# Attention set-up in a two-layer perceiver kernel: stacking and mask copies on two queues, latent projection ahead of the query rotation, row copies shared differently

**Profiler page.** One profiled execution on the slowest core, in us unless ns is written; L12 is line 12 of the kernel. 1 busy time (PEld: TensorE's weight loads), 2 busy tenths in 40 slices (PEclk: granted clock), 3 DMA queues, 4 the chain that ended last, 5 costly groups with the idle time before them and its releaser, 6 DMA issues. The chain is left out here.

```text
span 2215.0 us, 62661 instructions
## 1 busy us (share of the span) xinstructions
PE 1961.9 (89%) x27120; PEld 1200.7 (54%) x27120; DVE 1446.3 (65%) x2472; ACT 1271.1 (57%) x1799; POOL 208.9 (9%) x183
## 2 busy tenths in 40 slices
PE   8899999999898686999699999999999996668888
PEld 5577777777654443333355665655666653344333
DVE  3676777777535775555478878878788873376444
ACT  3476777777633452222278777787777775254222
POOL 4000000000201411111000000000000000040000
PEclk8899999999998578999799999999999998867999
DMA  3544454554101200111644545445545430210110
GB/s 136 119 126 124 129 134 130 131 134 122 40 0 29 30 2 20 39 35 31 133 76 85 90 91 92 84 93 93 94 86 89 92 47 1 39 22 1 38 29 29
DMA packets 63919, 161.46 MB, mean 73 GB/s; under 512 B 21796, under 2 KB 26020, under 8 KB 63268
## 3 DMA queue, kind: packets, MB, share of 16 engines
q1 hardware_dynamic: 63652, 157.53, 33.5%
HBM read 68.13 MB, written 1.05 MB: 31 GB/s over the span
## 5 line engine op out<-in xcount | busy, mean ns | idle before, releaser
L593 ACT ACTIVATE Pb<-ps 128x1024 f32<-128x1024 f32 (+2 forms) x640 | 633.7, 1001 | 207.8 <-PE ps L542 159.9
L647 DVE TENSOR_REDUCE MX<-ps 128x2 f32<-128x804 f32 (+1 forms) x386 | 368.6, 985 | 68.6 <-PE ps L509 67.5
L562 PE MATMUL ps<-Pb,V 128*17 128x64 f32 (+1 forms) x13312 | 360.6, 248 | 9.7 <-issue 4.5
L649 DVE TENSOR_REDUCE MX<-ps 128x1 f32<-128x402 f32 (+1 forms) x512 | 277.9, 570 | 108.9 <-PE ps L513 100.6
L562 PEld LDWEIGHTS ps<-Pb,V 128*17 128x17 f32 (+1 forms) x13312 | 256.3, 97 | 97.3 <-issue 64.6
L509 PE MATMUL ps<-KST,QW 50*128 50x402 bf16 (+1 forms) x1024 | 177.3, 342 | 31.3 <-ACT V L612 17.3
L542 PE MATMUL ps<-QW,KST 50*128 50x128 bf16 (+1 forms) x3328 | 166.0, 220 | 29.7 <-ACT Pb L593 29.2
L493 PE MATMUL ps<-W,CT 128*128 128x128 f32 (+1 forms) x1144 | 169.2, 287 | 0.0
L513 PE MATMUL ps<-KST,QW 96*128 96x402 bf16 (+1 forms) x512 | 155.7, 343 | 8.9 <-issue 4.9
L542 PEld LDWEIGHTS ps<-QW,KST 50*128 50x128 bf16 (+1 forms) x3328 | 101.5, 96 | 113.3 <-ACT Pb L593 83.5
L485 PE MATMUL ps<-CT,W 128*128 128x402 f32 (+1 forms) x352 | 146.2, 541 | 13.5 <-DMA CT<-ctxT 11.9
(11 more groups left out here) (239 smaller groups left out, 2759.9 us busy)
## 6 DMA issues: line engine op xcount, KB each, us to landing
CT<-ctxT SPq DMA_DIRECT2D x44, 800.5 KB, 4.8
KST<-HL SPq DMA_DIRECT2D x320, 100.1 KB, 3.0
KST<-C SPq DMA_DIRECT2D x320, 100.1 KB, 3.0
ABO<-ctxT SPq DMA_DIRECT2D x10, 800.5 KB, 5.1
T<-ctxT SPq DMA_DIRECT2D x10, 800.5 KB, 4.4
KST<-HL SPq DMA_DIRECT2D x128, 50.0 KB, 2.7
KST<-C SPq DMA_DIRECT2D x128, 50.0 KB, 2.7
CT<-experts SPq DMA_DIRECT2D x32, 192.0 KB, 2.3
```

Of the source, the lines that this page charges most:

```text
L562: mm = nc.tensor.matmul(ps[32 * quad:32 * quad + m, SUM, oc:oc + nh * S], V[0:n, b % 2, tile, v0:v0 + m], Pb[0:n, buffer(b, x), ti * att.W ...
L593: nc.scalar.activation(Pb[0:n, buffer(b, x), 0:banks * 512].rearrange("p (a c) -> p a c", a=banks), score_banks(b, x)[0:n, 0:banks, :], AC ...
L647: nc.vector.reduce_max(MX[:, b % 2, 2 * j:2 * j + 2], work(job)[:, :, 0:n], AX.X).then_inc(freed["dve"], 1)
L649: nc.vector.reduce_max(MX[:, b % 2, j:j + 1], work(job)[:, 0:n], AX.X).then_inc(freed["dve"], 1)
```

**Starting point.**

| | value |
|---|---|
| median of 3 runs | 2218.91 us (2211.12 to 2220.21) |
| profiled execution, own time | 2216.74 us |
| profiled execution, span | 2215.0 us |
| mean granted TensorE clock | 0.929 |
| PE busy | 1961.9 us, 89% |
| VectorE busy | 1446.3 us, 65% |
| ScalarE busy | 1271.1 us, 57% |
| GpSimd busy | 208.9 us, 9% |
| one stacking DMA on SyncE's queue | 0.59 to 0.78 us from the start of its issue to the next |
| the two row copies of VectorE in a pair | 1.31 us together |
| the two row copies of ScalarE in a pair | 1.07 us together |

**Task.**

```python
# layer 0: cross-attention to the context, 8 heads
qh = (x @ wq.T + bq); kh = (memory @ wk.T + bk); vh = (memory @ wv.T + bv)
a = softmax(einsum('bhnd,bhmd->bhnm', qh, kh) / sqrt(d))
...
# layer 0: self-attention, 16 heads of 8, latent keys and rotary embedding, masked by pages of 32 tokens
q = rope(x @ wq)
c_kv = x @ w_down                 # 128 -> 64, the latent
k = rope(c_kv @ wk_up); v = c_kv @ wv_up
...
# layer 1: cross-attention, 16 heads; then self-attention, 16 heads, over the 16 tokens of each
# item that a small scorer (x -> relu -> sigmoid) ranks highest
imp = sigmoid(relu(x @ Ws1 + bs1) @ Ws2 + bs2); mask = top-16 of imp per item
```

**Change tried.** Stacking of queries in the first cross-attention, of queries in the second, of keys in both self-attentions: half of the DMAs are issued by ScalarE instead of SyncE. Of the 16 mask copies of the second self-attention, SyncE issues 4 and ScalarE 12. In the first self-attention the latent is computed before the query rotation, and the key rotation has its own sum buffer. In the second, the key projection writes the other four PSUM banks and waits for the scorer instead of for the query's low parts. GpSimd sets the ones of V before it waits for the stacked queries. In the self-attention loop, both row copies of the first item of a pair go to ScalarE, so that it does three of four.

```diff
--- before.py
+++ after.py
@@ -359,25 +359,26 @@
                     dve_scale(c)
             return out_s, n + 1
 
-        def split_rows(role, eng, call, done, stacked, kind):
+        def split_rows(role, eng, call, done, stacked, kind, by_act):
...
             stacked_s = sem(f"stacked_{kind}")
-            if role == "sp":
+            if role in ("sp", "act"):
                 eng.wait_ge(done[0], done[1] + NC - 1)
-                for g in range(4):
+                for g in by_act if role == "act" else [g for g in range(4) if g not in by_act]:
                     for p, part in enumerate((0, 0, 1)):
                         eng.dma_start(stacked[32 * p:32 * p + 32, g, :],
                                       HLQ[32 * g:32 * g + 32, part, :]).then_inc(stacked_s, 16)
             return stacked_s, (call + 1) * 12 * 16
 
-        def split_halves(role, eng, call, done, stacked, kind):
+        def split_halves(role, eng, call, done, stacked, kind, by_act=()):
 
 
             stacked_s = sem(f"halves_{kind}")
             parts, order = (HLQ, (0, 0, 1)) if kind == "q" else (HL, (0, 1, 0))
-            if role == "sp":
+            if role == "sp" or role == "act" and by_act:
                 eng.wait_ge(done[0], done[1] + NC - 1)
-                for g in range(4):
+                for g in by_act if role == "act" else [g for g in range(4) if g not in by_act]:
                     for h in range(2):
                         row, c0 = 64 * h, 32 * g + 16 * h
                         if kind == "q":
@@ -388,21 +389,21 @@
                         eng.dma_start(stacked[row + 34:row + 50, g, :], parts[c0:c0 + 16, order[2], :]).then_inc(stacked_s, 16)
             return stacked_s, (call + 1) * 16 * 16
 
-        def project_split(role, eng, call, weights, bname, ready, parts):
+        def project_split(role, eng, call, weights, bname, ready, parts, bank=lo_bank):
...
                 if role == "pe":
                     eng.wait_ge(ready[0], ready[1] + c)
-                    nc.tensor.matmul(lo_bank(c), weights, ck(T, c), start=True, stop=True).then_inc(pe_s, 1)
+                    nc.tensor.matmul(bank(c), weights, ck(T, c), start=True, stop=True).then_inc(pe_s, 1)
                 if role == "act":
                     eng.wait_ge(pe_s, n + c + 1)
-                    nc.scalar.activation(ck(parts[:, 0, :], c), lo_bank(c), ACT.Identity,
+                    nc.scalar.activation(ck(parts[:, 0, :], c), bank(c), ACT.Identity,
                                          bias=bias(bname)).then_inc(hi_s, 1)
                 if role == "dve":
                     eng.wait_ge(hi_s, n + c + 1)
-                    nc.vector.scalar_tensor_tensor(ck(parts[:, 1, :], c), lo_bank(c), bias(bname), ck(parts[:, 0, :], c),
+                    nc.vector.scalar_tensor_tensor(ck(parts[:, 1, :], c), bank(c), bias(bname), ck(parts[:, 0, :], c),
                                                    ALU.add, ALU.subtract).then_inc(lo_s, 1)
             return lo_s, n + 1
 
@@ -794,7 +795,6 @@
                         if kind == "H" and b + 2 < B:
                             dve_keys_low(b + 2, j)
             if role == "pool":
-                eng.wait_ge(*inputs_ready)
                 eng.wait_ge(sem("ones_set"), 2 + past)
                 for u in range(2):
                     if u:
@@ -802,6 +802,7 @@
                     nc.gpsimd.memset(V[:, u, :, 0:att.NV].rearrange("p t (h e) -> p t h e", h=att.H)[:, :, :, att.d],
                                      1.0).then_inc(vones, 1)
                 eng.wait_ge(vones, 2 * past + 2)
+                eng.wait_ge(*inputs_ready)
                 pool_queries(0)
                 pool_queries(1)
                 for b in range(B):
@@ -842,9 +843,10 @@
                 if job[1] < pairs:
                     owner.append(job)
                     filled_at[job] = len(owner)
-                    for by, n in emptied_by[job[0]].items():
+                    by_job = {"act": 2} if job[0] == "R" and job[2] == 0 else emptied_by[job[0]]
+                    for by, n in by_job.items():
                         count[by] += n
-                    emptied_at[job] = {by: count[by] for by in emptied_by[job[0]]}
+                    emptied_at[job] = {by: count[by] for by in by_job}
 
             def work(job):
                 return ps[:, 4 + (filled_at[job] - 1) % 4, :]
@@ -901,7 +903,7 @@
 
             def pe_scores(p):
                 for u in range(2):
-                    for by in ("act", "dve"):
+                    for by in emptied_at[("R", p, u)]:
                         eng.wait_ge(*emptied(("R", p, u), by))
                 if before + p:
                     eng.wait_ge(exps, before + p)
@@ -942,8 +944,9 @@
             def act_shift_rows(p):
                 for u in range(2):
                     eng.wait_ge(*filled_with(("R", p, u)))
-                    nc.scalar.activation(queries(p, u)[32:34, :], work(("R", p, u))[32:34, :], ACT.Copy
-                                         ).then_inc(freed["act"], 1)
+                    for row in (32, 96) if u == 0 else (32,):
+                        nc.scalar.activation(queries(p, u)[row:row + 2, :], work(("R", p, u))[row:row + 2, :], ACT.Copy
+                                             ).then_inc(freed["act"], 1)
 
             def act_output(p):
                 eng.wait_ge(pv, before + p + 1)
@@ -979,9 +982,8 @@
                                                ALU.mult, ALU.subtract).then_inc(negm, 1)
 
             def dve_shift_rows(p):
-                for u in range(2):
-                    eng.wait_ge(*filled_with(("R", p, u)))
-                    nc.vector.tensor_copy(queries(p, u)[96:98, :], work(("R", p, u))[96:98, :]).then_inc(freed["dve"], 1)
+                eng.wait_ge(*filled_with(("R", p, 1)))
+                nc.vector.tensor_copy(queries(p, 1)[96:98, :], work(("R", p, 1))[96:98, :]).then_inc(freed["dve"], 1)
 
 
 
@@ -1274,7 +1276,7 @@
                     nc.vector.tensor_tensor(ck(X, c), ck(X, c), ck(T, c), ALU.add).then_inc(s, 1)
             return s, 1
 
-        def rotary(role, eng, call, wname, rows, srcT, ready, parts):
+        def rotary(role, eng, call, wname, rows, srcT, ready, parts, sums):
 
             s = {k: sem(f"rot_{k}") for k in ("pe", "cos", "sin", "rot", "hi", "lo")}
             n = call * NC
@@ -1283,6 +1285,8 @@
             for c in range(NC):
                 if role == "pe":
                     eng.wait_ge(ready[0], ready[1] + c)
+                    if call:
+                        eng.wait_ge(s["sin"], n - NC + c + 1)
                     nc.tensor.matmul(lo_bank(c), w(wname, 0, D, rows=rows), srcT[0:rows, c * CH:(c + 1) * CH],
                                      start=True, stop=True)
                     nc.tensor.matmul(hi_bank(c), w(wname, D, 2 * D, rows=rows), srcT[0:rows, c * CH:(c + 1) * CH],
@@ -1291,9 +1295,7 @@
                     def tab(k):
                         return W[:, o + k * S:o + (k + 1) * S].unsqueeze(1).broadcast_to([128, nb, S])
                     eng.wait_ge(s["pe"], n + c + 1)
-                    if call:
-                        eng.wait_ge(s["lo"], c + 1)
-                    nc.vector.tensor_tensor(ck(A, c).rearrange("p (b q) -> p b q", b=nb),
+                    nc.vector.tensor_tensor(ck(sums, c).rearrange("p (b q) -> p b q", b=nb),
                                             lo_bank(c).rearrange("p (b q) -> p b q", b=nb), tab(0), ALU.mult
                                             ).then_inc(s["cos"], 1)
                     nc.vector.tensor_tensor(ck(Bt, c).rearrange("p (b q) -> p b q", b=nb),
@@ -1301,13 +1303,13 @@
                                             ).then_inc(s["sin"], 1)
                     eng.wait_ge(s["cos"], n + c + 1)
                     eng.wait_ge(s["sin"], n + c + 1)
-                    nc.vector.tensor_tensor(ck(A, c), ck(A, c), ck(Bt, c), ALU.add).then_inc(s["rot"], 1)
+                    nc.vector.tensor_tensor(ck(sums, c), ck(sums, c), ck(Bt, c), ALU.add).then_inc(s["rot"], 1)
                 if role == "act":
                     eng.wait_ge(s["rot"], n + c + 1)
-                    nc.scalar.activation(ck(parts[:, 0, :], c), ck(A, c), ACT.Copy).then_inc(s["hi"], 1)
+                    nc.scalar.activation(ck(parts[:, 0, :], c), ck(sums, c), ACT.Copy).then_inc(s["hi"], 1)
                 if role == "pool":
                     eng.wait_ge(s["hi"], n + c + 1)
-                    nc.gpsimd.tensor_tensor(ck(parts[:, 1, :], c), ck(A, c), ck(parts[:, 0, :], c),
+                    nc.gpsimd.tensor_tensor(ck(parts[:, 1, :], c), ck(sums, c), ck(parts[:, 0, :], c),
                                             ALU.subtract).then_inc(s["lo"], 1)
             return s["lo"], n + 1
 
@@ -1661,6 +1663,16 @@
                         sp_tree(sweep, tree, tree % SLOTS)
             return s["out"], 1
 
+        def mask_dmas(role, eng, queue, rows):
+
+
+            if role == queue:
```

(34 more changed lines are left out.)

**Predicted.** TensorE was seen as busy 89% of the span, but waiting on one queue's copies in the attention set-ups. Terms 7 + 7.5 + 6.5 + 2 + 7 = 30 us off 2218.9 gave 2189 us, range 2176 to 2204.

**Effect.** The kernel now needs 1.5% less time.

The changed kernel took 2182.76 us (median of 4 runs, 2176.0 to 2184.92), the kernel before 2215.01 us (4 runs, 2206.98 to 2220.21). The ratio is 0.9846, 95% interval 0.9813 to 0.9879. The prediction said 2189 us, 2176 to 2204.

The account below looks back on a forecast made before the run.

Parts of the forecast that it names:

- both loops: Both self-attention loops: one 0.65 us copy to ScalarE takes 0.25 of 4.25 us off a pair, 3 + 4 us.
- first self-attention, latent first: First self-attention set-up: query rotation starts some 3.5 us later, keys are ready some 7 us earlier; counted as 7 us.
- second self-attention, masks off the queue: Second self-attention set-up: twelve of sixteen mask copies leave the query stacking's queue, key projection waits less; about 7.5 us.
- second queue for the stacking: Stacking in the attention set-ups: about half of the possible saving, 1.5 + 2 + 3 us, 6.5 in all.
- memset ahead of the wait: Both cross-attentions: moving the memset off the queries' path gives 1 us in the second and about 1 in the first.
- ScalarE has room: Self-attention loops: ScalarE, busy 7.21 of 12 us, can take one more row copy of 0.65 us.
- the doubt: Stacking: doubtful that two queues halve it, since one already keeps the DMA engines 0.92 busy at 138 GB/s.
- The path named for a slower end: ScalarE, issuing 4 to 5 us, delays cross-attention copies and bounds low-clock pairs; second queue gains nothing: 2226 us, slower 0.02.

**Why the prediction was right in sum, and where it was off.**

The changed kernel took 2182.76 us where 2189 was predicted, 32 us less than before where 30 was. The largest single cause is the self-attention loop: giving ScalarE both row copies of the first item of a pair, with nothing else changed, made the kernel 0.8% faster (ratio 0.992, 0.9893 to 0.9948) and the two loops 14.0 us shorter. The rest are the set-ups, 17.5 us in four stretches.

That the sum came so near is partly luck: the loops gave 7.7 us more than was counted, the set-ups 5.5 us less.

| term | predicted | measured |
|---|---|---|
| both loops | 7 | 14.7 (alone 14.0) |
| first self-attention, latent first | 7 | 5.3 |
| second self-attention, masks off the queue | 7.5 | 6.6 (alone 6.8) |
| second queue for the stacking | 6.5 | 3.5 (alone 0.6 in the set-ups) |
| memset ahead of the wait | 2 | 2.1 |
| sum, before rounding | 30 | 32.1 |

The measured values of the set-up terms are the stretches of the kernel before less those of the changed kernel with all stacking on one queue; for the second queue, the latter less the changed kernel. The loops are measured with an uncertainty of about 2 us, since loops with the same code differed by up to 2.4 us between profiles. No run changed the memset alone; its value is what is left in the two cross-attentions.

**The loops: the mechanism was right, the size was half.** The prediction took the idle time shown in front of TensorE's maxima, 0.26 us, off a pair of 4.25 us and held that TensorE then bounds it near 4.0 us at the low clock. It bounds it at 3.73 us. The idle time shown is what is left behind the end of the matmul before; while the maxima waited for the bank, the short values matmul ran with nothing beside it. With the bank free, values and maxima start 0.01 us apart and overlap, which gives another 0.26 us. Distances between starts show it, the idle time doesn't.

The other omission was the clock: the forecast counted most pairs at the low one. In the changed kernel the first loop began at 0.50 (1.2 GHz) with TensorE busy 9.00 of 9.00 us, and then the clock stood at 1.00 (2.4 GHz). With the loop part alone it was the same, TensorE busy 13.00 of 13.00 us and then 0.90 and 1.00. The kernel before ran its first loop at 0.50 up to 796 us, in pairs of 4.24 to 4.25 us, and only four pairs of its second loop, at 1.00, took 3.85 to 3.87 us, with VectorE without idle time at both clocks. In the changed kernel pairs at 1.00 took 3.24 us, still with VectorE without idle time, and then 3.38 us, set by ScalarE.

An estimate of the shares in the first loop, from the distances between the score matmuls: at 0.50 throughout, the change would have taken 6.1 us off the first twelve distances, and the eight of them that ran at 1.00 took off 3.5 us more. The last three lost 1.8 us, since ScalarE takes its 3.38 us there too (before 3.72, 2.61 and 2.02 us). Together that is 7.8 us; the loop was 8.0 us shorter.

With the other item's copy moved instead, TensorE was busy 11.9 to 12.5 of 13 us, the clock stayed at 0.50 throughout the first loop, and that loop showed no gain (69.13 us, before 69.01); in the second loop it reached 1.00 in a stretch with TensorE busy 9.83 of 13 us. So what brings the clock up isn't settled here: no run changed it by itself. What is shown is what it is worth in the changed kernel: 3.73 us a pair at the one level, 3.24 to 3.38 at the other.

The prediction's "ScalarE has room" held at the low clock (busy 7.92 of 9.00 us) and not at the full one: there it is busy 13.54 of 14.00 us and sets the pair of 3.38 us. No run moved a further copy to it.

**Which copy is moved matters, not only how much.** VectorE at 11.49 of 12 us looked like a plain shortage of VectorE. Moving the second item's copy takes as much off VectorE, and leaves it idle, yet the kernel took 0.998 of the time before (0.9955 to 1.0005), where the first item's copy gave 0.992 (0.9893 to 0.9948). The bank that the maxima need next is the first item's: TensorE again waited 0.27 us behind VectorE's copy from it, and a pair took 4.17 us at the low clock, against 4.25 before and 3.73. At the full clock the load alone gave part of it: 3.56 us a pair, against 3.85 before and 3.24 to 3.38. The Trainium skill, "Perfetto Trace Analysis", section "Optimizing Scalar/DVE Operations", says that with a saturated VectorE, moving some work to ScalarE may make sense. This case agrees, but puts the order of the buffers before the load.

**The second queue: the doubt was right, half of it was still too much.** The prediction counted only half of what two queues could save, 6.5 us, because one queue kept the DMA engines 0.92 busy. Over ten microseconds of the first self-attention's key stacking, one queue moved 140 GB/s at a DMA share of 0.94 (722 to 732 us of the kernel before), two moved 185 GB/s at 0.93 (704 to 714 us), so a share near 0.9 didn't mean that no more could be moved. But the last copy also landed later after its issue: first maxima 3.8 us behind the last issue's end instead of 2.5. Put into the kernel before by itself, the second queue gave a ratio of 0.9991 (0.9968 to 1.0013). In the second cross-attention it even costs 0.6 us, for the queries land 0.8 us later and ScalarE is held in issuing. The Trainium skill, "DMA: Bandwidth & Descriptors", section "Issuing engines are not separate DMA queues", says that DMAs from several engines run on the same 16 DMA engines and that this saves only sequencer time. By the landings this case mostly agrees, 3.5 us in all; the rate of 140 and then 185 GB/s for copies of 64 and 128 KB shows that one queue hadn't filled them.

**The latent first: too much by 1.7 us.** The keys' parts were ready 6.5 us earlier in the set-up (30.1 us into it, before 36.6), nearly the 7 us of the forecast, but the query copies start 3.8 us later and the keys' copies queue behind them. The prediction counted the earlier keys and left out that the queue, which had been empty from 711.6 to 720.8 us, would be full, so that the first key copy was issued 1.2 us after the keys' parts were ready: with this part alone the set-up was 5.3 us shorter.

**The masks** came in at 6.6 us of 7.5: put into the kernel before alone, they let the stacking start 7.4 us earlier, and the small mask copies slowed it by 0.7 us. The key projection moved up with them didn't add to it, as in its old order the keys' parts were ready some 4.7 us before their copies' turn. **The memset** gave 0.95 and 1.11 us, as forecast. The path named for a slower end was ScalarE held in issuing, and then the limit of the pairs at the low clock. ScalarE was held, 8.63 us where 4 to 5 were named, and the second cross-attention lost 0.6 us by the second queue. The limit of the pairs it became only at the full clock, at 3.38 us, below the 3.85 of before.

**What to carry to other kernels.**

When an engine is busy for nearly all of a loop, ask which buffer its slowest release holds, and move that piece of work: here the same load off VectorE was worth 14 us for one item's copy and 4.7 us for the other's. Read a loop's gain from distances between starts, not from idle time before an instruction, and work the loop out at both clock levels: here TensorE limited it at the low one, VectorE and then ScalarE at the full one. A second queue for copies that already followed one another without a gap was worth 3.5 us here, and in one of four places it cost; twelve issues taken off the queue were worth nearly their full issue time, 6.8 of 7.4 us.

**What the runs showed of the hardware.**

- Two queues issuing at once: an issue lasted up to 1.53 us in the changed kernel and up to 2.23 us with the second queue alone, on one queue 0.58 to 0.81; the rate over ten microseconds rose from 140 to 185 GB/s at DMA shares of 0.94 and 0.93; and a set of 16 query copies of 1.5 MB landed 0.8 us later than from one queue.
- Small copies are not free beside large ones: 12 mask copies of 4 KB on one queue made 32 stacking copies on the other 0.7 us longer (24.14 to 24.81 us).
- The granted clock stayed at 0.50 for nearly all of the first loop before (734 to 796 us), with TensorE busy 12.2 of 13 us; in the changed kernel it was 1.00 from 20 us into that loop, behind a stretch with TensorE busy 9.00 of 9.00 us. The second loop of the kernel before rose to 1.00 for a while behind TensorE busy 3.74 of 4 us and fell back, so these stretches don't single out what brings it up.
- VectorE's second small product of the shift (128x16) took 0.18 us at 725.50 us, just ahead of GpSimd's query products (725.69), and 0.98 us at 729.52 us, 0.10 us behind the start of theirs. So GpSimd's work seems to be part of what VectorE spends on a pair: the two small products took 1.24 us together in the pairs of 4.25 us and 0.86 us in those of 3.85. No run took GpSimd's products away.
